# Attention in split fp32 on one Trainium2 core: head 2's projections three steps later, the first maxima's rows among head 0's transfers, and a half product in each lead step

## What was changed

Head 2's `base_product`, `projections` and factors move from lead step -4 to lead step -1 (factors to steps 0 to 3), behind the first group's maxima on TensorE and ScalarE. GpSimd's scaling and splitting for head 2 is put three steps later in its program. SyncE issues the first group's maxima rows ahead of head 0's last block of queries, in place of lead step -2, and head 1's queries and keys stand two steps later in its program. In each lead step TensorE makes one more product of 256 columns into PV, which nothing reads.

```diff
--- before.py
+++ after.py
@@ -66,6 +66,11 @@
     return other, other + 1
 
 
+EARLY_BASES = 2
+
+LATE_BASE = -1
+
+
 def nm_at(t):
 
     n = (t + 3) // 4
@@ -74,8 +79,10 @@
 
 def base_at(t):
 
+    if t == LATE_BASE:
+        return EARLY_BASES
     k = (t + 36) // T
-    return k if (t + 36) % T == 0 and 2 <= k < H else None
+    return k if (t + 36) % T == 0 and EARLY_BASES < k < H else None
 
 
 def factor_at(t):
@@ -83,8 +90,8 @@
     k, at = divmod(t + 41, T)
     if 3 <= k < H and at in FACTOR_STEPS:
         return k, FACTOR_STEPS.index(at)
-    k, at = divmod(t + 35, T)
-    return (k, at) if k == 2 and at < LV else None
+    at = t - LATE_BASE - 1
+    return (EARLY_BASES, at) if 0 <= at < LV else None
 
 
 def sum_at(t):
@@ -102,7 +109,6 @@
 
 FACTOR_STEPS = (0, 3, 4, 7)
 FIRST_STEP, LAST_STEP = -LEAD, STEPS + 2
-EARLY_BASES = 2
 
 
 def ring_table():
@@ -125,7 +131,7 @@
 
 
 def ring_of_base(k):
-    t = T * k - 36
+    t = T * k - 36 if k > EARLY_BASES else LATE_BASE
     return k if k < EARLY_BASES else RING[t] + (nm_at(t) is not None)
 
 
@@ -421,12 +427,14 @@
 
             sp.wait_ge(parts_ready, V)
             for b in range(NB):
+                if b == NB - 1:
+                    maxima_rows(0)
                 queries(sp, 0, b, gq[0][b])
                 first_keys(sp, b)
 
             for t in range(FIRST_STEP, LAST_STEP):
 
-                k, at = divmod(t + 20, T)
+                k, at = divmod(t + (18 if t < T - 8 else 20), T)
                 if 1 <= k < H:
                     if at in (0, 2, 3, 8):
                         b = (0, 2, 3, 8).index(at)
@@ -439,7 +447,7 @@
                             sp.wait_ge(b_made, SCORES[T * (k - 1) - 1] + BT)
                         keys(sp, k, at - 4, gk[k % 2])
                 n, at = divmod(t + 2, BT)
-                if at == 0 and 0 <= n < H * NB:
+                if at == 0 and 1 <= n < H * NB:
                     maxima_rows(n)
                 k, at = divmod(t - 19, T)
                 if at == 0 and 0 <= k < H - 1:
@@ -591,7 +599,7 @@
                 if t == STEPS - 8:
                     biased(2)
                     biased(3)
-                k, at = divmod(t + 32, T)
+                k, at = divmod(t + (29 if t < T else 32), T)
                 if 2 <= k < H:
                     if at < LV // 2:
                         scale_factor(k, 2 * at)
@@ -957,6 +965,8 @@
                     base_product(base_at(t))
                 if last_sum_at(t) is not None:
                     last_sum(last_sum_at(t))
+                if t < 0:
+                    pe.matmul(PV[:, 0:QB // 2], ident[:], xT[:, 0:QB // 2], start=True, stop=True, skip_group_check=True)
                 if t == WO_AT:
                     output(0)
                 if t == TURN_AT:
```

## The program it belongs to

```python
q, k, v = proj(Wq, bq), proj(Wk, bk), proj(Wv, bv)          # of layernorm(x)
attn_scores = jnp.einsum('bhqd,bhkd->bhqk', q, k) / jnp.sqrt(jnp.float32(D))
time_diffs = jnp.abs(t[:, None] - t[None, :])
decay_masks = dp[:, :, None, None] ** time_diffs[None, None, :, :]
decay_mask = jnp.einsum('hnqk,hn->hqk', decay_masks, mix)   # mix = softmax(mix_weights)
attn_probs = jax.nn.softmax(attn_scores * decay_mask[None], axis=-1)
out = jnp.einsum('bhqk,bhkd->bhqd', attn_probs, v)
...
x = x + attention(layernorm(x))
x = x + experts(layernorm(x))
```

## The kernel as it stood

| what | before |
|---|---|
| time, median of 3 runs (lowest to highest) | 1003.83 us (1003.18 to 1009.4) |
| the profiled execution: time; span | 1001.27 us; 999.5 us |
| PE, ACT, DVE, POOL busy | 95%, 83%, 83%, 41% |
| the chain that ended last: PE, ACT, DVE | 85%, 5%, 4% |
| granted TensorE clock, 30 to 40 us | 1.00 |
| the same, 40 to 50, 50 to 60, 60 to 70, 70 to 80 us | 0.61, 0.67, 0.50, 0.68 |
| the same, 80 to 90 us and on to 300 us | 1.00 |
| PE busy in 60 to 70 us; in 80 to 90 us | 3.11 of 10 us; 9.99 of 10 us |

### Its profile

The page is one execution under the profiler, slowest core; times in us unless marked ns, Lnnn a source line. Parts: engine busy times, 40 slices in busy tenths (PEclk is TensorE's granted clock), DMA queues, the critical chain, the costliest instruction groups (busy, mean ns, idle before and its releaser), DMA issues.

```text
span 999.5 us, 19159 instructions
## 1 busy us (share of the span) xinstructions
PE 947.9 (95%) x6652; PEld 525.0 (53%) x6652; DVE 825.4 (83%) x1495; ACT 833.5 (83%) x1590; POOL 409.5 (41%) x569
## 2 busy tenths in 40 slices
PE   2769999999999999999999999999999999999998
PEld 1335444444444454444444444445444377877886
DVE  5768888888888898888888888889898678888876
ACT  4338898989898988989898988988787788888896
POOL 0644444443545444543445454444118313323222
PEclk9859999999999999999999999999999999999999
DMA  3473625262543636352534526355730050405050
GB/s 101 107 151 63 133 62 112 63 123 62 104 93 73 120 64 124 64 110 61 118 75 92 107 59 134 67 108 131 140 129 6 24 89 8 95 12 96 1 96 10
DMA packets 35296, 84.70 MB, mean 85 GB/s; under 512 B 10768, under 2 KB 19856, under 8 KB 28992
## 3 DMA queue, kind: packets, MB, share of 16 engines
q1 hardware_dynamic: 34072, 82.51, 40.6%
q10 hardware_dynamic: 1128, 0.97, 0.3%
HBM read 15.98 MB, written 1.11 MB: 17 GB/s over the span
## 4 chain that ended last, share of the span: by engine, by line
PE 85%; ACT 5%; DVE 4%; issue 3%; DMA 1%; SPq 1%; POOL 1%; ACTq 0%; POOLq 0%; DVEq 0%
PE PV L894 26%; PE B L861 21%; PE A L826 13%; PE B L872 3%; PE A L1002 3%; PE A L1004 3%; PE A L1003 3%; PE B L1004 3%; PE B L1002 3%; PE B L1003 3%; ACT probs L742 2%; PE B L797 2%; PE B L971 1%; PE B L954 1%; ACT parts L664 1%
## 5 line engine op out<-in xcount | busy, mean ns | idle before, releaser
L742 ACT ACTIVATE probs<-B 128x512 f32<-128x512 f32 x1024 | 533.1, 600 | 63.9 <-PE B L861 63.1
L1152 DVE TENSOR_REDUCE mx<-A 128x1 f32<-128x1024 f32 x256 | 313.5, 1224 | 104.9 <-PE A L826 103.0
L861 PE MATMUL B<-stageQ,stageK 50*128 50x512 f32 (+2 forms) x1280 | 370.2, 396 | 9.5 <-issue 6.8
L826 PE MATMUL A<-stageK,stageQ 48*128 48x512 f32 (+2 forms) x1536 | 314.8, 382 | 6.1 <-DVE mx L1152 3.0
L861 PEld LDWEIGHTS B<-stageQ,stageK 50*128 50x128 f32 x1280 | 189.1, 191 | 180.4 <-ACT probs L742 110.0
L1159 DVE TENSOR_REDUCE mx<-A 128x1 f32<-128x896 f32 x256 | 276.5, 1080 | 0.0
L894 PE MATMUL PV<-probs,vh 128*32 128x512 f32 x2048 | 273.6, 606 | 0.0
L826 PEld LDWEIGHTS A<-stageK,stageQ 48*128 48x128 f32 x1536 | 188.8, 192 | 29.9 <-DVE mx L1164 5.6
L529 POOL CAST nmp<-nm 128x4 fp32r<-128x4 f32 x64 | 11.9, 186 | 386.8 <-DVE nm L1171 386.8
L872 PE MATMUL B<-ident,dm 64*128 64x64 f32 x512 | 121.3, 237 | 6.0 <-ACT parts L664 4.2
L504 POOL TENSOR_TENSOR parts<-parts 128x512 fp32r<-128x512 f32 x76 | 95.6, 1282 | 25.0 <-ACT parts L685 25.0
(11 more groups left out here) (155 smaller groups left out, 959.5 us busy)
## 6 DMA issues: line engine op xcount, KB each, us to landing
stageK<-parts SPq DMA_DIRECT2D x60, 320.0 KB, 5.0
stageQ<-parts SPq DMA_DIRECT2D x64, 256.0 KB, 3.5
stageK<-parts SPq DMA_DIRECT2D x60, 160.0 KB, 5.7
stageQ<-parts SPq DMA_DIRECT2D x64, 128.0 KB, 3.5
stageQ<-parts SPq DMA_DIRECT2D x64, 64.0 KB, 3.1
stageQ<-nmT SPq DMA_DIRECT2D x256, 4.0 KB
parts<-in_w SPq DMA_DIRECT2D x2, 2048.0 KB, 9.9
gates_a<-scratch SPq DMA_DIRECT2D x2, 1536.0 KB, 14.9
```

Source lines behind the costliest of these rows:

```text
L742: act.activation(probs[:, (BT * t + c) % PROBS, :], B[e % BRING][:, :], ACT.Exp)\
L826: return pe.matmul(out_, query_rows(k, i, v, DOT, P * r, P), key_rows(k, j, v, DOT, c0, cn), start=True, stop=True, skip_group_check=True)
L861: return pe.matmul(out_, key_rows(k, j, v, SHIFTED, P * r, P), query_rows(k, i, v, SHIFTED, c0, cn), start=True, stop=True, skip_group_che ...
L1152: dve.tensor_reduce(mx[:, n % 2, r, 0:1], A[0][:, :], AX.X, ALU.max).then_inc(a_free, 1)
```

## Measured

Change in run time: +0.53%.

The changed kernel takes 1009.96 us (median of 20 runs, 1006.05 to 1014.36) where the kernel before takes 1004.55 us (median of 20, 999.2 to 1009.5): a ratio of 1.0053, 95% interval 1.0038 to 1.0068, so about 5.3 us slower. The forecast was 1006 us, 999.5 to 1009.5.

What follows compares the result with a forecast made beforehand. The prediction took TensorE to bound the steps, but not the start. It summed 1003.8 - 3.8 + 5.0 + 1.5 = 1006.5, rounded down to 1006 us, range 999.5 to 1009.5.

Steps and rivals of the forecast that it cites:

- The loss at step 16: SyncE issues two blocks of head 2's late queries before step 16's maxima rows, leaving TensorE idle for 5.0 us.
- What stands behind the wait: After TensorE's idle time near step 16, probably some microseconds at the lower clock: about 1.5 us more.
- The gain at the start: First maxima rows go out near 53 us, step 0 flows from about 64 us: a gain of about 3.8 us.
- ScalarE then sets the pace: In steps 0 to 3, ScalarE, its spare time taken by head 2's factors, limits even if the clock rises; no separate size.
- The half products: At the start they may lift TensorE's clock, but ScalarE then sets the pace; no size of their own.
- Rounding down for slack: The sum of 1006.5 us was lowered to 1006, since neighbouring slack may absorb a little.

## Afterwards

### Why the prediction was right in its mechanism and wrong in its size

The main cause of the slower time is one line: GpSimd's scaling and splitting of head 2, put three steps later. Put alone into the old kernel it gives a ratio of 1.0075 (1.0048 to 1.0101, about 7.5 us slower); with it taken back out of the changed kernel, the ratio falls from 1.0053 to 0.9986.

- **The loss at step 16: right, with its chain.** The forecast said that three of head 2's low parts would fall behind GpSimd's shift of the fourth group of maxima, that SyncE, which issues in program order, would hold the maxima rows of step 16 behind two blocks of queries that wait for those parts, and that TensorE would stand still for 5.0 us. The profile has the last low part to 107.03 us, the queries from 107.07, the rows' last issue at 115.35 and a wait of 5.75 us. The 0.8 us over the forecast fit SyncE's part of the chain: from the end of the low parts to the last issue it took 8.3 us, where the forecast had 7.4. With the queries moved behind the rows in SyncE's program this wait vanished while GpSimd was as late as ever, which shows that the order of SyncE carried the delay; the time did not improve (a ratio of 1.0056), since SyncE was now late for the rows of step 24.
- **What stands behind the wait: under-sized, and the step that failed first.** The forecast put 1.5 us on it. The whole stretch from head 3's to head 4's projections grew by 9.7 us (45.44 to 55.13) in the changed kernel, 8.0 with the late line alone, so 2.1 to 3.9 us stand beside waits of 5.87 and 5.75 us. The granted clock fell to half (0.67 in 110 to 120 us, 0.65 in 120 to 130), and the forecast had that. What it left out is that SyncE stays late: with the wait filled by products the clock stayed at 1.00 and yet 7.8 us were lost, as the rows of steps 20 and 24 came 1.42 and 0.78 us too late. The half clock hides these waits, and full clock uncovers them, so the two can't be counted singly.
- **The gain at the start: its chain right, its size dependent on the clock.** The forecast was 3.8 us, from ScalarE's release: projections at 63.2 us (60.29 + 2.7 is rather 63.0), first exponential near 64. The profile has 63.76 and 64.44 (67.93 before), and the first PV products come 3.9 us earlier. The step that failed here is the sentence that ScalarE then sets the pace. At half clock TensorE does: it was busy 10.00 of 10 us and its steps took 4.30 us each, against the 2.7 of full clock. With the start's changes alone (the scaling at its old place, no half products) three groups of PV ran at half clock, and of 4.0 us at the first 0.8 were left at the fourth; in the changed kernel's own profile it was one group, and 3.6 were left. Over 12 runs the start's changes alone measured a ratio of 0.9977 (0.9957 to 0.9997), some 2.3 us, with an interval of 0.3 to 4.3 us that holds the forecast's 3.8.
- **The half products (one more product of 256 columns in each lead step): right that they decide nothing that can be told.** Without them the time was 1009.55 us, and the stretch up to head 3's projections 58.59 us against 58.64.
- **The sum.** Forecast: -3.8 + 5.0 + 1.5, rounded down to 1006 us. Measured apart: -2.3 for the start and +7.5 for the late scaling, 5.2 us together, and 5.3 for the whole change. The loss was put 1.0 us too low and the gain 1.5 us too high, by medians whose intervals hold both forecasts; in the two profiled executions it is the loss alone that was off (9.7 us against 6.5), and the gain was 4.0. A further 0.7 us is the starting point: the forecast added to 1003.83 us, the median of three runs, and 20 runs gave 1004.55. Together these carried the time just past the upper end of the range. Rounding down for slack that may absorb something went the wrong way too: SyncE had no slack there, but a backlog.

On the clock, the Trainium skill's page "TensorE: Matmul & The Clock Gate" (Part 1: The HAM clock gate) says that the number of slow matmuls at a start differs from run to run of the same kernel. The profiles here agree in kind: the changed kernel, the changed kernel with the wait at step 16 filled by products and the one with head 2's queries moved behind the rows do the same work up to there, and had one, two and two groups of PV products at half clock.

### What to carry to other kernels

Work given later to an engine off the critical path can be paid for by whatever stands behind its consumer in an in-order queue: look up the transfer that waits for it, and then what that queue holds behind that transfer. Price such a wait by the whole stretch until the queue has caught up, not by the first idle time alone; here waits of 5.8 to 5.9 us went with 8.0 to 9.7 us lost over the stretch. Reordering the queue without ending the lateness moved the wait here, from step 16 to step 24, and won nothing (1.0056 against 1.0053). And where the clock is still low, compare several executions before crediting a gain to a change: after the same work it came back one step earlier or later.

### What the runs showed of the hardware that was not expected

A TensorE that the profile shows as busy throughout can stay at half clock for 10 us. In the kernel with the start's changes alone (no half products, the scaling at its old place) the window from 70 to 80 us was busy 10.00 of 10 us at a granted clock of 0.50:

```profile
70.00:80.00 10.00, 10.00 (x50) 4.64 (x48) 5.02 (x9) 6.60 (x12) 4.62 (x4) 0.50 0.87 166
80.00:90.00 10.00, 10.00 (x81) 5.33 (x81) 8.56 (x14) 9.04 (x20) 5.95 (x11) 0.95 0.54 86
```

With the half products the lead steps of 50 to 60 us were busy 9.89 of 10 us and still at 0.50. So a busy share near one does not tell at which clock TensorE runs: the two rows above have the same busy time, with 50 products in the one at 0.50 and 81 in the one at 0.95.
